# A graph attention layer: earlier stores and split mask comparisons in the first stage, earlier masks and later maxima in the edge stage

## The diff under test

First stage: SyncE stores a tile of `ev` at lag 8 instead of 10; the mask tile `mk` is doubled, its store moves from lag 2 to 5, and VectorE makes the three comparisons in three steps (lags 2, 3, 4) instead of all at lag 1; on TensorE the transposes of the destinations (lag 1 instead of 0) and the mask products (lag 6 instead of 2) stand behind the step's main matmuls instead of ahead of them. Edge stage: ScalarE converts the masks of a tile at lag 10 instead of 11, ahead of the score copies; on VectorE the maxima over `pG` and the scores of the coming tiles stand behind the second half of the state update instead of ahead of it.

```diff
-            mk = sb("mk", [P, 3, 4, P], BF16, st)
+            mk = sb("mk", [P, 2, 3, 4, P], BF16, st)
...
-            DEPTH = 10
+            DEPTH = 8
 # sync, first stage
-                    a, g, o = at(0), at(2), at(10)
+                    a, g, o = at(0), at(5), at(8)
...
 # vector, first stage
-                    g0, g1, g2 = at(0), at(1), at(2)
+                    g0, g2 = at(0), at(5)
...
+                    for l in range(3):
+                        g1 = at(2 + l)
+                        if g1.live and g1.slot(4) == 0:
+                            k = g1.slot(8) // 4
+                            if l == 0:
+                                dve.wait_ge(d_turned, g1.n + 4)
+                                if g1.after(8):
+                                    dve.wait_ge(mask_out[k], 2 * (g1.n - 4 * k))
+                                    dve.wait_ge(flagged, g1.n - 4)
+                                    dve.wait_ge(met, g1.n - 4)
+                            own = dnear[:, 2 - l:6 - l].rearrange("p (t n) -> p t n", n=1).broadcast_to([P, 4, P])
+                            ins = nc.vector.tensor_tensor(mk[:, k, l], pR[:], own, ALU.is_equal)
+                            if l == 2:
+                                ins.then_inc(compared, 4)
 # tensor, first stage: both mask blocks now behind the main matmuls (m)
-                    g0, g2 = at(0), at(2)
+                    g0, g2 = at(1), at(6)
...
 # scalar, edge stage: the order c, u, z, v becomes c, z, v, u
-                    c, u, v, z = at(12), at(5), at(11), at(11)
+                    c, u, v, z = at(12), at(5), at(10), at(11)
...
 # vector, edge stage, from the end of new_made on (moved blocks, unchanged inside)
-                    if u.live and u.slot(4) == 0:
...
-                    for i in range(4):
-                        q = at(7 + i)
...
                     if z.live and z.slot(4) == 0:
...
                         nc.vector.tensor_tensor(per_head(kept[:, j]), per_head(pF[j][:, 0:D]), widened(gain[:, j, 0]), ALU.mult).then_inc(kept_made, 1)
+                    for i in range(4):
+                        q = at(7 + i)
+                        if q.live and q.slot(4) == 0:
+                            s = q.slot(16)
+                            dve.wait_ge(spread_out, q.n + i + 1)
+                            nc.vector.tensor_reduce(stt[:, s:s + 4, 2, 2 * i:2 * i + 2].rearrange("p t h -> p h t"), pG[:], AX_X, ALU.max).then_inc(largest, 1)
+                    if u.live and u.slot(4) == 0:
...
```

More of the change, by code:

```diff
@@ L314, in gat_kernel @@
             met = sem("met", st)
-            mask_out = sem("mask_out", st)
+            mask_out = [sem(f"mask_out{k}", st) for k in range(2)]
             bulk = sem("bulk", st)
             block = st.enter_context(nc.Block())
-            DEPTH = 10
+            DEPTH = 8
             @block.sync
@@ L330, in step @@
                     if g.live and g.slot(4) == 0:
+                        k = g.slot(8) // 4
                         sp.wait_ge(compared, g.n + 4)
                         own_wait(sp)
-                        sp.dma_start(mask_rows[:, bass.ds(g.n * (3 * P), 12 * P)], mk[:].rearrange("p l t n -> p (l t n)")).then_inc(mask_out, 16)
+                        sp.dma_start(mask_rows[:, bass.ds(g.n * (3 * P), 12 * P)], mk[:, k].rearrange("p l t n -> p (l t n)")).then_inc(mask_out[k], 16)
                     if o.live:
@@ L345, in _ @@
                     sp.wait_ge(rows_out[k], 32 * (NC // 4))
-                sp.wait_ge(mask_out, 4 * C)
+                sp.wait_ge(mask_out[0], 16 * ((C // 4 + 1) // 2))
+                sp.wait_ge(mask_out[1], 16 * (C // 8))
             @block.vector
@@ L389, in step @@
                         nc.vector.scalar_tensor_tensor(ev[:, k, :, DX + H:RW], self_raw[:, j], SLOPE, self_raw[:, j], ALU.mult, ALU.max).then_inc(self_scored, 1)
+                    for l in range(3):
[12 more added lines that the diff above has]
+                                ins.then_inc(compared, 4)
+                    if g2.live and g2.slot(4) == 0:
+                        dve.wait_ge(compared, g2.n + 4)
+                        own_wait(dve)
+                        nc.vector.tensor_reduce(meets[:, bass.ds(g2.n, 4)], mk[:, g2.slot(8) // 4, 1], AX_X, ALU.add).then_inc(met, 4)
                     if g0.live and g0.slot(4) == 0:
@@ L396, in step @@
                         nc.vector.tensor_copy(dnear[:], d_value[:, bass.ds(g0.n, 6)]).then_inc(near_ready, 4)
[L397 to L410, removed]
                 pipeline(dve, step, NC, DEPTH, 8)
@@ L502, in step @@
                             ins.then_inc(h_turned, 1)
[L503 to L516, removed]
                     if m.live:
@@ L528, in step @@
                             ins.then_inc(times_w, 1)
+                    if g0.live and g0.slot(4) == 0:
+                        pe.wait_ge(near_ready, g0.n + 4)
+                        if g0.after(4):
+                            pe.wait_ge(compared, g0.n)
+                        for t in range(4):
+                            ins = nc.tensor.transpose(pR[:, t], dnear[:, 2 + t:3 + t].broadcast_to([P, P]), ident[:])
+                        ins.then_inc(d_turned, 4)
+                    if g2.live and g2.slot(4) == 0:
+                        pe.wait_ge(compared, g2.n + 4)
+                        for t in range(4):
+                            nc.tensor.matmul(pL[:, bass.ds(g2.n + t, 1)], mk[:, g2.slot(8) // 4, 0, t], power_col[:], start=True, stop=True)
+                            for l in (1, 2):
+                                ins = nc.tensor.matmul(pL[:, bass.ds(g2.n + (256 + t), 1)], mk[:, g2.slot(8) // 4, l, t], ones_col[:], start=(l == 1), stop=(l == 2))
+                        ins.then_inc(flagged, 4)
                 pipeline(pe, step, NC, DEPTH, 8)
@@ L713, in step @@
                             nc.scalar.activation(m32[:, j, 2], mks[:, k // 4, 2, k % 4], ACT.Copy, scale=carry[:, bass.ds(v.n, 1), 1]).then_inc(masks_ready, 1)
+                    if u.live and u.slot(4) == 0:
+                        k = u.slot(16) // 4
+                        act.wait_ge(s_turned, u.n + 4)
+                        if u.after(8):
+                            act.wait_ge(spread_out, u.n - 4)
+                        nc.scalar.activation(sT[:, k % 2], pE[0:A2], ACT.Copy).then_inc(sT_ready, 4)
+                        act.wait_ge(mask_in[k], (u.n - 4 * k) + 16)
+                        nc.scalar.activation(apart[:, k % 2], mks[:, k, 0].rearrange("p t n -> p (t n)"), ACT.Copy, bias=-FAR, scale=FAR).then_inc(apart_ready, 4)
                 pipeline(act, step, C, DEPTH, 16)
@@ L852, in step @@
                         nc.vector.tensor_tensor(per_head(kept[:, j]), per_head(pF[j][:, 0:D]), widened(gain[:, j, 0]), ALU.mult).then_inc(kept_made, 1)
+                    for i in range(4):
[4 more added lines that the diff above has]
+                            nc.vector.tensor_reduce(stt[:, s:s + 4, 2, 2 * i:2 * i + 2].rearrange("p t h -> p h t"), pG[:], AX_X, ALU.max).then_inc(largest, 1)
+                    if u.live and u.slot(4) == 0:
+                        s = u.slot(16)
+                        S0 = SCORE * u.n
+                        k = u.slot(8)
+                        for i in range(4):
+                            dve.wait_ge(x_landed[k + i], 4 * (u.n - k) + 32)
+                        nc.vector.tensor_tensor(raw[:], xg[:, s:s + 4, 0:H], ag[:, s:s + 4], ALU.add).then_inc(scored, 4)
+                        dve.wait_ge(scored, S0 + 4)
+                        nc.vector.scalar_tensor_tensor(score[:, s:s + 4], raw[:], SLOPE, raw[:], ALU.mult, ALU.max).then_inc(scored, 4)
+                        dve.wait_ge(scored, S0 + 8)
+                        if u.after(4):
+                            dve.wait_ge(s_turned, u.n)
+                        nc.vector.tensor_copy(score_parts[:, :, 0:H], score[:, s:s + 4]).then_inc(scored, 4)
+                        dve.wait_ge(scored, S0 + 12)
+                        nc.vector.tensor_tensor(score_parts[:, :, H:A2], score[:, s:s + 4], score_parts[:, :, 0:H].bitcast(F32), ALU.subtract).then_inc(scored, 4)
                 pipeline(dve, step, C, DEPTH, 16)
```

## The computation

```python
h = maximum(layernorm(x), 0)
xp = (h @ W).reshape(n, 8, 32)
a_src, a_dst = einsum(xp, att_src), einsum(xp, att_dst)
# edges src -> dst, and one self edge per node
e = leaky_relu(a_src[src] + a_dst[dst], 0.2)
m = segment_max(e, dst); ex = exp(e - m[dst])
alpha = ex / (segment_sum(ex, dst)[dst] + 1e-16)
out = segment_sum(alpha[:, :, None] * xp[src], dst)
r = out + bias + h
out = x + relu((layernorm(r) * ln_g + ln_b) @ W1 + b1) @ W2 + b2
```

## Where the time went without the edit

| | us |
|---|---|
| time, median of 3 (lowest to highest) | 5030.54 (5024.69 to 5041.42) |
| the profiled execution's own time | 5054.22 |
| its span | 5052.4 |
| TensorE (PE) busy in the span | 4414.6 (87%) |
| VectorE (DVE) busy | 2636.4 (52%) |
| ScalarE (ACT) busy | 2392.8 (47%) |
| GpSimd (POOL) busy | 2265.2 (45%) |

### One profiled run, no edit

The page is one execution under the profiler, slowest core; times in us unless marked ns, Lnnn a source line. Parts: engine busy times, 40 slices in busy tenths (PEclk is TensorE's granted clock), DMA queues, the critical chain, the costliest instruction groups (busy, mean ns, idle before and its releaser), DMA issues. The chain is left out here.

```text
span 5052.4 us, 82158 instructions
## 1 busy us (share of the span) xinstructions
PE 4414.6 (87%) x20572; PEld 3275.9 (65%) x20572; DVE 2636.4 (52%) x8372; ACT 2392.8 (47%) x5441; POOL 2265.2 (45%) x2471
## 2 busy tenths in 40 slices
PE   6888888888888886888888888885999999999999
PEld 5666666666666664555455554553787877777777
DVE  4344343444344443544444444454777777777776
ACT  4444444444444442211111121122788888888885
POOL 1111111111111112545555555554878787878784
PEclk8777777777777776756666666665999999999999
DMA  4554445554455544222222222222555555555553
GB/s 149 186 173 165 165 165 183 183 184 165 165 173 195 181 165 147 74 66 69 66 69 67 70 66 66 70 67 95 201 205 207 203 208 202 208 201 209 201 209 123
DMA packets 446117, 753.83 MB, mean 149 GB/s; under 512 B 36762, under 2 KB 339228, under 8 KB 445980
## 3 DMA queue, kind: packets, MB, share of 16 engines
q1 hardware_dynamic: 411484, 669.69, 38.7%
q0 software_dynamic: 34496, 82.74, 5.9%
HBM read 384.33 MB, written 367.97 MB: 149 GB/s over the span
## 5 line engine op out<-in xcount | busy, mean ns | idle before, releaser
L525 PE MATMUL p<-wx,hT 128*128 128x272 f32 x4704 | 1064.5, 378 | 195.7 <-ACT ev L469 195.7
L525 PEld LDWEIGHTS p<-wx,hT 128*128 128x128 f32 x4704 | 864.2, 255 | 298.7 <-ACT ev L469 179.7
L450 POOL TENSOR_TENSOR norm<-ven,half 128x4 f32<-128x4 f32 x196 | 202.4, 1033 | 1455.2 <-issue 1314.3
L376 DVE TENSOR_TENSOR hT<-pt,hT 128x512 fp32r<-128x512 f32 x392 | 256.3, 688 | 1062.9 <-ACT hT L478 1062.5
L469 ACT ACTIVATE ev<-p 128x272 f32<-128x272 f32 x784 | 287.0, 397 | 951.8 <-PE p L527 562.8
L1079 PE MATMUL p<-nT,w1p 128*128 128x512 f32 x2352 | 636.0, 406 | 5.8 <-DVE uT L943 5.8
L1067 PE MATMUL p<-w2p,uT 128*128 128x256 f32 x4704 | 598.9, 283 | 0.9 <-DVE y L973 0.9
L1067 PEld LDWEIGHTS p<-w2p,uT 128*128 128x128 f32 x4704 | 564.2, 189 | 1.5 <-issue 1.5
L996 POOL TENSOR_TENSOR r<-hs_,msg 128x1024 f32<-128x1024 f32 x196 | 469.4, 2395 | 116.5 <-issue 75.0
L1079 PEld LDWEIGHTS p<-nT,w1p 128*128 128x128 f32 x2352 | 414.4, 189 | 125.5 <-issue 54.3
L999 POOL TENSOR_TENSOR xb<-xs_,b2b 128x1024 f32<-128x1024 f32 x196 | 465.0, 2373 | 0.0
(11 more groups left out here) (145 smaller groups left out, 7310.3 us busy)
## 6 DMA issues: line engine op xcount, KB each, us to landing
xp_rows<-ev SPq DMA_DIRECT2D x196, 544.0 KB, 6.5
state_rows<-ev SPq DMA_DIRECT2D x196, 544.0 KB, 6.8
xs<-in_x SPq DMA_DIRECT2D x196, 512.0 KB, 7.4
xs_<-in_x SPq DMA_DIRECT2D x196, 512.0 KB, 3.3
msg<-state_rows SPq DMA_DIRECT2D x196, 512.0 KB, 5.1
out<-y SPq DMA_DIRECT2D x196, 512.0 KB, 3.2
mask_rows<-mk SPq DMA_DIRECT2D x49, 384.0 KB, 2.4
mks<-mask_rows SPq DMA_DIRECT2D x49, 384.0 KB, 3.4
```

The lines of the kernel that those rows point to most:

```text
L525: nc.tensor.matmul(p1[:, q, 0:DX], hT[d][:, j, c, q * P:(q + 1) * P], wx[e][:, c], start=(n == 0 and c == 0), stop=False)
```

## Expected

TensorE was taken to set the pace, starved in the first stage and without slack in the edge stage. 5030 - 565 (first stage) + 235 (edge stage), last stage untouched, gave 4700 us, between 4480 and 4940.

## Measured

Faster: a run takes 9.5% less time than it did.

The change makes the kernel faster: 4555.39 us (median of 4, 4546.57 to 4563.26) against 5030.74 us in the same comparison, a ratio of 0.9053 (95% interval 0.903 to 0.9075), 475 us less.

What follows compares the result with a forecast made beforehand.

Steps and rivals of the forecast that it cites:

- Two pauses with a low clock behind them: First stage: evictions waiting for a store and transposes waiting 2.6 us for a copy leave the clock at 0.5 for about 10 us.
- The size of the first stage's gain: First stage: a step falls from 9.9 to 7.0 us, 196 x 2.9 = 565 us less.
- the floor: First stage: TensorE needs 6.5 us a step, read from a stretch at clock 0.96 with 8.18 us for 50 instructions.
- The added half microsecond: First stage: a step expected at 7.0 us instead of 6.5, since transfers then share a busier queue.
- The edge stage's loss: Edge stage: later maxima delay pG, 309 us more; earlier masks remove a pause, some 75 us; net 235 us more.
- Both terms: Edge stage: 309 us more from the later maxima, and some 75 us less from the earlier masks.
- the first term: Edge stage: pG waits for the later maximum, 2.1 us in three steps of four, 309 us more.
- The way to the other side: First stage starved by late loads at 9.4 us a step, edge stage losing 340 us: 5270 us; chance of slower 0.12.

## Review

### Why the prediction was right, and where its sizes were off

The main cause of the 475 us: the first stage no longer makes TensorE pause twice in every four steps, once for a store of evicted rows that stood in SyncE's queue behind a mask store, and once for a copy of destinations that VectorE made late in its step. With the first stage changed alone the kernel took 4328.07 us against 5018.94, 691 us less. The edge stage gives a part back, because its maxima now stand between the state update and TensorE's next products: with the maxima alone put back into their old place the kernel took 4221.21 us against the full change's 4555.39, some 330 us less. The forecast was 4700 us.

**Two pauses with a low clock behind them: right.** The prediction said that the wait for the store and the wait for the copy starve TensorE, and that the granted clock falls to half behind each. In the kernel before, the main products ran at half speed for a time behind all ten of the store's pauses between 800 and 1200 us, and behind eight of the ten of the copy's. Storing two steps sooner alone gained 391 us and took the store's pause away; moving the mask work alone gained 274 us and took the copy's; together that is 665 of the 691. A pause of 2.6 us in four steps can hold only 127 us by itself; the rest of the 274 is not its length. With TensorE kept busy by useless products in both pauses, and every wait left in its place, the clock was 1.00 through the stage instead of 0.73, and the kernel took 4771.56 us against 5045.51. So of the stage's 730 us at least some 274, and up to some 330, are clock that the pauses took away. The rest is the waiting itself, which at the full clock is some 8 us in four steps (4 x (8.33 - 6.05) = 9.1 us with the pauses filled and without them, less 1.2 us that are the useless products' own). The Trainium skill, TensorE: Matmul & The Clock Gate, Part 1, says that the throttled state is the default and that activity releases it; the run with the filled pauses agrees, 1.00 against 0.73.

**The size of the first stage's gain: too small.** The prediction took 6.5 us a step as the floor, added half a microsecond for transfers that share a busier queue, and came to 7.0 us and 565 us. The step measured 6.05 us, and the stage gained 730 us. The floor was too high by 0.45 us, 88 us in 196 steps, and that less for its clock of 0.96 than for its mix of instructions. The 40 instructions of a step are a mean over four steps, and twelve of those 160 are mask products that take 0.3 us together (706.61 to 706.93 us in the kernel after); the stretch that the floor was read from has none of them. Without them the kernel after, at 1.00, takes 23.9 us for 148, which is 6.46 us for 40. The added half microsecond was wrong outright, 98 us. (The two make 186 us of a miss of 165; the step's time leaves out the stage's start and end.) TensorE waits for no transfer after the change, and transfers land sooner, although more bytes move per microsecond (286 against 175 GB/s). Before, the store of rows landed 6.5 and 6.8 us after issue and the load 7.4; after, these are (DMA issues; KB, median us to landing):

```profile
xp_rows<-ev SPq DMA_DIRECT2D x196, 544.0 KB, 3.4
state_rows<-ev SPq DMA_DIRECT2D x196, 544.0 KB, 4.8
xs<-in_x SPq DMA_DIRECT2D x196, 512.0 KB, 5.3
```

The old order made bursts. SyncE issued nothing from 969.9 to 996.6 us, where the mask store stood at the head of its queue, and then four tiles' stores and loads within 15 us (SyncE's queue in the kernel before):

```profile
968.50 1.38 SPq L329 DMA_DIRECT2D xs<-in_x  x1
996.59 0.36 SPq L334 DMA_DIRECT2D mask_rows<-mk  x1
...
1010.10 1.44 SPq L329 DMA_DIRECT2D xs<-in_x  x1
```

In four neighbouring stretches of 10 us its DMA engines were at 1.04, 0.73, 0.00 and 0.26:

```profile
1000.00:1010.00 10.00, 6.70 (x22) 5.28 (x23) 4.03 (x14) 4.95 (x13) 1.40 (x3) 0.54 1.04 348
1010.00:1020.00 10.00, 10.00 (x51) 8.28 (x51) 3.46 (x13) 5.36 (x13) 1.41 (x3) 0.78 0.73 256
1020.00:1030.00 10.00, 7.38 (x32) 5.89 (x31) 3.55 (x14) 4.09 (x9) 1.40 (x3) 0.73 0.00 0
1030.00:1040.00 10.00, 9.77 (x58) 8.06 (x57) 5.26 (x16) 3.55 (x7) 1.42 (x3) 0.75 0.26 92
```

The kernel after has 0.76, 0.95, 0.84 and 0.87 in its own stretches at the same times. Storing two steps sooner was enough for the short landings: with that edit alone they were 3.4, 4.9 and 5.5 us, and with the mask work moved alone they stayed at 6.5, 7.0 and 7.3. That it is the bursts which made them long fits this, but was not tried by itself.

**The edge stage's loss: right in its mechanism, and in its size in part by luck.** The prediction said that the next pG products wait for a maximum that now waits for kept and the last pF product, 2.1 us in three steps of four, 309 us, and that earlier masks gain 75 us: net 235. The stage lost 222 us. The trace shows the chain product, kept, maximum, pG as forecast, with TensorE's loads still for 2.37 us. By the runs the late maxima cost some 330 us (7.10 to 8.81 us a step) and the earlier masks gained 107 us (with masks sooner and the maxima in their old place 4221.21 us, with the old edge stage 4328.07). Both terms were a little small and nearly cancelled, which is luck. So is a part of the first term's own size. TensorE waits for the maximum in every step and not in three of four, by 1.7 us on average; and the forecast has no term for the clock, which fell from 0.68 to 0.58. By the windows with the old and the late maxima, TensorE's idle time grew from 0.94 to 1.87 us a step and its busy time, at the lower clock, from 6.17 to 6.93. So a little over half of the loss is waiting and the rest the clock, as far as these two windows tell; no run separated them.

**The way to the other side** that the prediction named, loads that come too late when they are issued only two steps ahead, did not happen: VectorE waits for no load between 140 and 1200 us. The last stage kept its time, 1549 us, as said.

### What to carry to other kernels

Read TensorE's pauses together with the granted clock behind them: here 391 and 274 us hung on two pauses of some 4 and 2.6 us in every four steps. A store that frees a buffer and stands in a queue behind one that waits for another engine needs steps to spare: here two steps sooner were worth 391 us, with the mask store still ahead of it. Small side work on an engine (here the masks) goes behind the main work, a step after its inputs are made. Moving work behind a dependent chain pays only if nobody waits for the moved work: here TensorE waited for the maxima, and taking the maxima out of VectorE's state chain cost some 330 us instead of gaining.

### What the runs showed of the hardware

- Useless products in TensorE's pauses made the kernel 274 us faster (0.9453, 0.9422 to 0.9483) with nothing else changed, by a granted clock of 1.00 instead of 0.73 in the first stage.
- Behind a pause that was cut to 1.63 us the main products stayed at full speed (1.00 us for six); behind one of 3.33 us they took 1.73 us. In the run with more such products they took 1.73 us behind a pause of 1.98 us and 1.03 us behind one of 1.74 us.
- A transfer of the same size landed in 3.4 us instead of 6.5 us at a higher mean rate (286 against 175 GB/s), with its store issued two steps sooner.
- With a loop body longer by 528 products and their weight loads (2 groups of 96 + 168), TensorE stopped once in a turn, for 4.05 to 7.29 us in the three turns between 940 and 1140 us, and an instruction queue (the link between the two is inferred) moved 232 packets instead of 34. The Trainium skill, Runtime: NRT & Kernel Launch, Instruction fetch mechanics, says that an engine's instruction memory is refilled in blocks of 16 KiB; 3.80 MB in 232 packets are 16.4 KB each, which agrees.
